# A language-model tower block on one NeuronCore: the part ahead of the scan, rearranged into 64 steps

## The chip, the cores and the metric

The kernel runs on one core of a Trainium2 chip. The time is that of the device for one execution, in microseconds (us). A core has a matrix engine (PE; its weight loads are shown as PEld), a vector engine (DVE), a scalar engine (ACT), GpSimd (POOL) and a queue engine (SP), and 16 DMA engines between device memory and the on-chip memories SBUF and PSUM (eight banks of 512 f32 for each of 128 partitions). Engines run their own instruction lists in order and wait for each other by semaphores.

## What is computed

4096 tokens (two sequences of 2048), width 512. Cut to what matters:

```python
probs = softmax(table, axis=1)                  # 168 x 512
h = probs[x]                                    # each token is one of 168 rows
xn = rmsnorm(layernorm(h)) * norm_w
x_inner, z = split(xn @ in_proj_w.T)            # 1024 + 1024
u = silu(causal_conv4(x_inner) + conv_b)        # per channel, along time
B, C, r = split(u @ x_proj_w.T)                 # 16 + 16 + 1
dt = softplus(r * dt_w + dt_b)
s[t] = exp(dt * A) * s[t-1] + (dt * u) * B      # 1024 channels x 16 states, the scan
y = (sum_n s * C + D * u) * silu(z)
h = h + y @ out_proj_w.T + layernorm(h)
g, up = lut[gate_idx], lut[up_idx]              # weights are indices into 16 values
h = h + (silu(xn2 @ g.T) * (xn2 @ up.T)) @ lut[down_idx].T
```

Since a token is one of 168 values, all up to in_proj is done once for 168 rows, and is then gathered per token by a matmul with a one-hot matrix. The f32 rows of x are split into three bf16 parts (`xpart`, rows 0 to 127, and `xpack`, the three parts of the 40 others stacked as 120 rows), so that this is exact.

## The kernel before

**Head.** The table is normalised on DVE, ACT and POOL, transposed on PE (L609) and multiplied with in_proj: 2 row tiles x 4 groups of 512 columns, four matmuls of f32 each (L620). ACT copies the banks (SiLU for z), DVE splits the x half in bf16 parts (L1021 to L1024), SP stores the rows of z and of the residual, and moves the parts of the 40 rows. Only after that does the first loop start.

**First loop, `Fori(0, NA)`, 8 iterations of 512 tokens (TA).** Two kinds of work share it. One is the path of x for 8 channel tiles (e): PE gathers 128 channels x (512 + 3) tokens into PSUM (`gather`, L646: four bf16 matmuls of 512 columns and four of 3, the halo of the convolution), ACT makes the first tap (L825), DVE the three others (L1059, reading PSUM), ACT the SiLU (L808), PE x_proj (L653, f32). At the end of an iteration PE spreads the dt row over the partitions (L675), ACT makes softplus as Relu plus ln(1 + exp(-|.|)) (L844, L846, L853, L858), DVE adds the two parts (L1076), SP and ACT store u, dt, B and C.

The other is the feed-forward weights: 33 tiles of 128x512 indices. For each of 16 values DVE makes one product (index == v) * lut[v] (L1042, `products`), and PE transposes its four 128x128 blocks and adds them up in a bank (L631, `weight_tile`); ACT copies the bank to `ffw` (L814). Four buffers `prod` hold the products between DVE and PE. Each iteration makes four tiles (WPC). The first has its 16 products spread over the 8 channel tiles (`beside`); the other three follow after the x path of the iteration. The 33rd tile comes after the loop.

**The scan.** 16 chunks (NB) of 256 tokens, 32 quads of 4 states each: POOL makes the input (L569), ACT the decays (L949), DVE the scan in PSUM (L1109) and the product with C (L1120), PE sums by transposes (L750), with out_proj and the feed-forward part of earlier chunks placed into the slots by `plan()`. SP loads channel tiles (`load_tile`) and B and C rows (L463, L470). Its buffers lie where those of the first loop lay, so SP waits until all stores of the loop have landed and all products are made, and loads only then.

The order of each engine's work is the order of its code.

## Time and profile before

| | us |
|---|---|
| median of 3 runs (lowest, highest) | 2504.29 (2503.29, 2504.78) |
| the profiled execution | 2504.09 |
| its span, first to last instruction | 2502.3 |
| busy in the span: PE, DVE, ACT, POOL | 2208.8, 2246.7, 1644.8, 1731.4 |
| granted TensorE clock, mean (1 is 2.4 GHz) | 0.933 |

A row of a view by line names the line of the kernel, the engine, the operation, what it writes and reads, and how often; then busy time, mean duration in ns, and the time for which its engine stood idle before it, with what ended that. In a timeline a row gives start and length in us, and in brackets the idle time before it. The records of neighbouring instructions of an engine can overlap, so the distance between starts, not the length, tells what an instruction costs in a row of them.

### The profile page before, as it was taken

What the parts mean: (1) busy time and instruction counts of PE and PEld (TensorE: products, weight loads), DVE (VectorE), ACT (ScalarE), POOL (GpSimd) and SP (SyncE); (2) the same over time, 40 slices, a digit from 0 to 9 for tenths busy, and PEclk for the clock granted to TensorE, in tenths of its full rate; (3) what the DMA queues carried; (4) which work ended last, traced back from release to release, by engine and by line L of the source; (5) the groups of instructions that cost most, each with busy time, mean ns of one, the idle gap of its engine ahead of it and who ended that gap; (6) DMA issues with size and microseconds to landing.
All of it is one profiled execution on the core that took longest, in us unless ns stands there. A gap on an engine that the chain in (4) does not pass through costs nothing.

```text
span 2502.3 us, 36164 instructions
## 1 busy us (share of the span) xinstructions
PE 2208.8 (88%) x11624; PEld 1597.5 (64%) x11624; DVE 2246.7 (90%) x2039; ACT 1644.8 (66%) x4323; POOL 1731.4 (69%) x1578
## 2 busy tenths in 40 slices
PE   4889999946699898989898999898998989898999
PEld 1566666645475767676666767585757676666756
DVE  2888889879999999999999999999999999999940
ACT  2666667745676767676776667676767676766632
POOL 0000000067889999999999998989999999999932
PEclk9899999965798999999999999999999999999999
DMA  4232333231222212131313131222212131313000
GB/s 135 68 124 89 97 120 94 92 143 43 84 70 64 95 47 92 48 102 34 102 38 110 39 102 51 85 68 72 89 55 89 51 102 35 102 34 114 22 13 13
DMA packets 90194, 189.35 MB, mean 76 GB/s; under 512 B 12236, under 2 KB 45644, under 8 KB 89532
## 3 DMA queue, kind: packets, MB, share of 16 engines
q1 hardware_dynamic: 58940, 136.66, 16.8%
q0 software_dynamic: 9216, 25.17, 4.4%
q10 hardware_dynamic: 21888, 25.69, 3.0%
q8 instruction: 73, 1.20, 0.2%
q14 instruction: 77, 0.63, 0.1%
HBM read 143.75 MB, written 43.50 MB: 75 GB/s over the span
## 4 chain that ended last, share of the span: by engine, by line
DVE 40%; PE 21%; POOL 20%; issue 15%; DMA 2%; ACT 1%; DVEq 0%; SPq 0%; POOLq 0%; ACTq 0%
DVE psum L1109 31%; POOL work L569 14%; PE psum L631 9%; DVE work L1120 5%; PE psum L646 3%; PE psum L653 3%; POOL work L552 2%; PE psum L728 2%; PE psum L722 2%; POOL work L555 1%; DMA work<-token_r,work 1%; PE psum L710 1%; DVE work L1076 1%; PE psum L620 1%; POOL work L536 1%
## 5 line engine op out<-in xcount | busy, mean ns | idle before, releaser
L569 POOL TENSOR_TENSOR work<-work 128x1024 f32<-128x1024 f32 x512 | 1226.5, 2400 | 36.5 <-DVE psum L1109 35.8
L1109 DVE TENSOR_TENSOR_SCAN psum<-psum,work 128x1024 f32<-128x1024 f32 x512 | 1171.4, 2288 | 11.7 <-POOL work L569 11.7
L949 ACT ACTIVATE psum<-work,small 128x255 f32<-128x255 f32 x2048 | 845.7, 458 | 0.0
L750 PE MATMUL psum<-ident,work 128*128 128x128 f32 x4096 | 595.3, 293 | 203.9 <-DVE work L1120 203.8
L750 PEld LDWEIGHTS psum<-ident,work 128*128 128x128 f32 x4096 | 497.3, 150 | 389.1 <-DVE work L1120 233.2
L1120 DVE TENSOR_TENSOR work<-psum,work 128x1024 f32<-128x1024 f32 x512 | 625.3, 1221 | 42.4 <-DVE psum L1109 0.5
L722 PE MATMUL psum<-work,ffw 128*128 128x256 f32 x2816 | 650.1, 379 | 0.8 <-ACT work L899 0.8
L722 PEld LDWEIGHTS psum<-work,ffw 128*128 128x128 f32 x2816 | 516.2, 190 | 67.2 <-issue 6.7
L536 POOL TENSOR_TENSOR work<-work 128x512 f32<-128x512 f32 x64 | 82.1, 1283 | 502.0 <-DMA work<-chan 502.0
L870 ACT ACTIVATE small<-psum 128x4 f32<-128x4 f32 x448 | 77.4, 173 | 446.8 <-DVE work L1120 445.8
L728 PE MATMUL psum<-ffw,work 128*128 128x512 f32 x704 | 323.4, 593 | 0.0
L1042 DVE TENSOR_SCALAR work<-work 128x512 f32<-128x512 int32 x528 | 233.9, 484 | 34.7 <-PE psum L631 34.4
L631 PE MATMUL psum<-ident,work 128*128 128x128 f32 x2112 | 259.2, 280 | 3.9 <-DVE work L1042 3.7
L631 PEld LDWEIGHTS psum<-ident,work 128*128 128x128 f32 x2112 | 236.3, 144 | 32.2 <-DVE work L1042 21.6
L710 PE MATMUL psum<-outw,work 128*128 128x512 f32 x512 | 251.6, 628 | 0.0
L728 PEld LDWEIGHTS psum<-ffw,work 128*128 128x128 f32 x704 | 124.9, 190 | 113.9 <-issue 113.8
L552 POOL TENSOR_TENSOR work<-work 128x256 f32<-128x256 f32 x176 | 128.5, 730 | 69.5 <-ACT work L908 68.3
L1059 DVE SCALAR_TENSOR_TENSOR work<-psum,work 128x512 f32<-128x512 f32 x192 | 142.6, 746 | 17.3 <-ACT work L825 13.1
L710 PEld LDWEIGHTS psum<-outw,work 128*128 128x128 f32 x512 | 98.5, 208 | 89.0 <-issue 89.0
L944 ACT ACTIVATE psum<-small 128x4 f32<-128x4 f32 x512 | 89.3, 174 | 87.7 <-DVE work L1120 62.7
L555 POOL TENSOR_TENSOR work<-work 128x256 f32<-128x256 f32 x176 | 128.2, 728 | 13.8
L580 POOL TENSOR_TENSOR work<-work,small 128x4 f32<-128x4 f32 x448 | 90.7, 202 | 64.8 <-POOL work L569 0.9
(94 smaller groups left out, 1502.1 us busy)
## 6 DMA issues: line engine op xcount, KB each, us to landing
work<-bc SPq DMA_DIRECT2D x128, 512.0 KB, 4.7
work<-chan SPq DMA_DIRECT2D x64, 512.0 KB, 3.4
chan<-work ACTq DMA_DIRECT2D x16, 1024.0 KB, 6.7
chan<-work SPq DMA_DIRECT2D x16, 1024.0 KB, 6.8
work<-widx SPq DMA_DIRECT2D x33, 256.0 KB, 2.7
out<-work ACTq DMA_DIRECT2D x32, 256.0 KB, 2.0
work<-in_wT SPq DMA_DIRECT2D x1, 4096.0 KB, 13.5
work<-ids_a SPq DMA_DIRECT2D x9, 257.5 KB, 8.0
```

The lines of the kernel that those rows point to most:

```text
L552: nc.gpsimd.tensor_tensor(g[:, 0, :], g[:, 0, :], g[:, 1, :], ALU.mult).then_inc(gate_x_up, 1)
L555: nc.gpsimd.tensor_tensor(mid[:, o, :], g[:, 0, :], th[o % 2], ALU.mult).then_inc(mid_ready, 1)
L569: ins = nc.gpsimd.tensor_tensor(dbu[at % ND], dtu[pair % 2][:, e % 2, :].rearrange("p (a t) -> p a t", a=1).broadcast_to([P, QN, TB]), b_r ...
L631: mm = nc.tensor.matmul(bank[:, P * c:P * c + P], prod[v % 4][:, P * c:P * c + P], ident[:], is_transpose=True, start=(v == 0 and c == 0), ...
L710: mm = nc.tensor.matmul(bank, yg[:, e, tt], outw[:, e, :], start=(e == 0), stop=(e == ET - 1))
L722: mm = nc.tensor.matmul(bank[:, TB * m:TB * m + TB], ffw[:, OT * m + n, P * d:P * d + P], xn2t[:, d, :], start=(d == 0), stop=(d == DK - 1))
L728: mm = nc.tensor.matmul(bank, mid[:, o, P * n:P * n + P], ffw[:, 2 * OT + o, :], start=(o == 0), stop=(o == OT - 1))
L750: mm = nc.tensor.matmul(p_yt[:, e % 2, b2, :], hc[at % NG][:, i, P * b2:P * b2 + P], ident[:], is_transpose=True, start=(q % QP == 0 and i ...
L949: nc.scalar.activation(hq[at % 2][:, i, 1:TB], tiles[pair % 2][:, e % 2, 0, 1:TB], ACT.Exp, scale=a_neg[:, n:n + 1]).then_inc(da_ready, 1)
L1042: nc.vector.tensor_scalar(prod[v % 4], widx_sb[t % 2], float(v), lut_sb[:, v:v + 1], ALU.is_equal, ALU.mult).then_inc(prod_ready, 1)
L1109: nc.vector.tensor_tensor_scan(h, h, dbu[at % ND].rearrange("p i t -> p (i t)"), 0.0, ALU.mult, ALU.add).then_inc(scanned, 1)
L1120: nc.vector.tensor_tensor(hc[at % NG], hq[at % 2], c_rep[:, QN * g:QN * g + QN, :], ALU.mult).then_inc(hc_ready, 1)
```

## The change

The head and the first loop are rewritten without a loop instruction, as 64 steps (8 blocks of 512 tokens x 8 channel tiles) and 8 more.

- Weight products are made for two tiles at once: one DVE instruction of 1024 elements and 8 transposes into two banks, 16 pairs. The 33rd tile (now the first) has 16 products of 512. From step 8 on each step has four such products; the ring `prod` has three buffers.
- The gather has no halo matmuls. ACT copies the gathered block to `xin` in SBUF, POOL moves the last three columns to its front for the next block (or clears them), and DVE reads the taps from there.
- The packed 40 rows are made by in_proj itself (its stationary operand holds these rows three times), so no DMA moves them. The rms norm's scale is computed from the variance, for both row tiles at once.
- The in_proj groups of z and the first tile run on PE inside steps 0 to 4; gathers start after the first half of x.
- Softplus of a block is spread over steps of the next one and a half blocks; its Exp and Ln share one table that is loaded by hand. dt goes to `dt_sb`.
- Buffers are laid out so that SP can load the first scan tiles, B and C before the last products are made; B and C have a buffer per group.
- The scan's own instructions are as before; the gather of silu(z) for chunk 0 is one slot later.

The core of the diff:

```diff
-WPC = (WTILES - 1) // NA
+STEPS = NA * ET
+WP = (WTILES - 1) // 2
+LEAD = 8
+RING = 3
...
+def items_by(s):
+
+    return min(WP * LUTN, max(0, 4 * (s + 1 - LEAD)))
+
+
+def items_of(s):
+
+    return range(items_by(s - 1), items_by(s))
...
-        relu = ra.cut([ET, TA])
-        ra.at = 16384
         xpart = ra.cut([3, DI], BF16)
         xpack = ra.cut([DI], BF16)
+        oha = [ra.cut([2, TA], BF16) for _ in range(2)]
+        xin = ra.cut([ET, TA + HALO])
+        prod = [ra.cut([2 * DM]) for _ in range(RING)]
+        widx_sb = [ra.cut([2 * DM], I32) for _ in range(2)]
+        acc = [ra.cut([TA]) for _ in range(3)]
+        pre = [ra.cut([TA]) for _ in range(2)]
+        idsa = ra.cut([TA], I32)
+        bcs = ra.cut([TA])
+        u_sb = ra.cut([ET, TA])
...
+            def load_pair(j):
+                if j >= 2:
+                    sp.wait_ge(prod_ready, LUTN * (j - 1))
+                sp.dma_start(widx_sb[j % 2].rearrange("p (a c) -> p a c", a=2),
+                             widx[2 * j + 1:2 * j + 3, :, :].rearrange("a p c -> p a c")
+                             ).then_inc(widx_loaded[j % 2], 16)
...
+            sp.dma_start(inw[:, 0], in_w[0]).then_inc(s_in[0], 16)
...
+            load_pair(0)
+            load_pair(1)
+            sp.wait_ge(full_b_ready, 2)
+            for t, r in VT:
+                sp.dma_start(token_r[P * t:P * t + r, :], full_b[0:r, t, :]).then_inc(token_stored, 16)
+            load_ids(1)
+            sp.dma_start(outw[:], out_wT.rearrange("(e p) d -> p e d", p=P)).then_inc(s_outw, 16)
+            sp.wait_ge(z_ready, 4)
+            for t, r in VT:
+                sp.dma_start(token_z[P * t:P * t + r, :], full_z[0:r, t, :]).then_inc(token_stored, 16)
+            sp.dma_start(token, ids_b.rearrange("c (b p) -> p (c b)", p=P), allow_slow_non_contiguous=True
+                         ).then_inc(token_loaded, 16)
...
+            for r in range(STEPS):
+                i, e = divmod(r, ET)
+                if r >= LEAD + 4 and (r - LEAD) % 4 == 0 and (r - LEAD) // 4 + 1 < WP:
+                    load_pair((r - LEAD) // 4 + 1)
+                if e == 5 and i + 2 < NA:
+                    load_ids(i + 2)
+                if e == 6:
+                    store_u(i, 0)
+                if i > 0:
+                    if e == 2:
+                        store_u(i - 1, 1)
+                    elif e == 3:
+                        store_bc(i - 1)
+                if i > 1 and e == 2:
+                    store_dt(i - 2)
...
+            def move_halo(s):
+                i, e = divmod(s, ET)
+                pool.wait_ge(conv_done, s + 1)
+                if (i + 1) * TA % SEQ == 0:
+                    nc.gpsimd.memset(xin[:, e, 0:HALO], 0.0).then_inc(halo_ready, 1)
+                else:
+                    nc.gpsimd.tensor_copy(xin[:, e, 0:HALO], xin[:, e, TA:TA + HALO]).then_inc(halo_ready, 1)
...
+            def in_proj_z(t, e):
+                pe.wait_ge(s_in[1], 16)
+                pe.wait_ge(x_split, (1, 3, 2, 4)[2 * t + e])
+                r = (P, V1)[t]
+                for c in range(DK):
+                    mm = nc.tensor.matmul(psum[0:r, 2 + 2 * e + t, :], xnt[:, c, P * t:P * t + r],
+                                          inw[:, 1, c, DM * e:DM * e + DM], start=(c == 0), stop=(c == DK - 1))
+                mm.then_inc(z_banked, 1)
...
+            def weight_item(g):
+                j, v = divmod(g, LUTN)
+                if v == 0:
+                    if j < 2:
+                        pe.wait_ge(z_ready, (3, 4)[j])
+                    else:
+                        pe.wait_ge(ffw_ready, j)
+                pe.wait_ge(prod_ready, g + 1)
+                for c in range(2 * DK):
+                    mm = nc.tensor.matmul(p_w[j % 2][:, P * c:P * c + P], prod[g % RING][:, P * c:P * c + P], ident[:],
+                                          is_transpose=True, start=(v == 0 and c % DK == 0),
+                                          stop=(v == LUTN - 1), skip_group_check=True)
+                mm.then_inc(prod_used, 1)
+
...
+            def gather(s):
+                i, e = divmod(s, ET)
                 if e == 0:
-                    pe.wait_ge(oha_ready, 2 * i + 4)
-
...
+                    pe.wait_ge(oha_ready, 2 * i + 2)
+                if i == 0 and e % 4 == 0:
+                    pe.wait_ge(x_split, e // 2 + 2)
+                if s >= 2:
...
                 w = [xpart[:, m, cols] for m in range(3)] + [xpack[0:3 * V1, cols]]
-                for lo, n in ((0, TA), (TA, HALO)):
...
+                for m in range(4):
+                    oh = oha[i % 2][:, 0, :] if m < 3 else oha[i % 2][0:3 * V1, 1, :]
+                    mm = nc.tensor.matmul(pg[s % 2], w[m], oh, start=(m == 0), stop=(m == 3))
                 mm.then_inc(gathered, 1)
...
+            in_proj_x(0, 0)
+            in_proj_x(1, 0)
+            in_proj_x(0, 1)
+            gather(0)
+            gather(1)
+            in_proj_x(1, 1)
+            for p in range(STEPS + LEAD):
+                if p + 2 < STEPS:
+                    gather(p + 2)
+                if p == 0:
+                    in_proj_z(0, 0)
+                elif p == 1:
+                    in_proj_z(1, 0)
+                elif p == 2:
+                    first_tile()
+                elif p == 3:
+                    in_proj_z(0, 1)
+                elif p == 4:
+                    in_proj_z(1, 1)
+                if p < STEPS:
+                    for g in items_of(p):
+                        weight_item(g)
+                if 0 <= p - 2 < STEPS:
+                    x_proj(p - 2)
+                if p >= ET + 2 and (p - 2) % ET == 0:
+                    spread_dt_row((p - 2) // ET - 1)
+                if p >= STEPS:
+                    for g in items_of(p):
+                        weight_item(g)
 
...
+            def first_tap(s):
+                i, e = divmod(s, ET)
+                act.wait_ge(gathered, s + 1)
+                if s >= ET:
+                    act.wait_ge(halo_ready, s - ET + 1)
+                else:
+                    act.wait_ge(s_const, 8)
+                if s >= 3:
+                    act.wait_ge(conv_done, s - 2)
+                nc.scalar.activation(xin[:, e, HALO:HALO + TA], pg[s % 2], ACT.Copy)
+                nc.scalar.activation(acc[s % 3], pg[s % 2], ACT.Identity, scale=cw[:, e, 3:4], bias=cb[:, e:e + 1]
+                                     ).then_inc(acc_ready, 1)
...
+            def silu(s):
+                i, e = divmod(s, ET)
+                act.wait_ge(conv_done, s + 1)
+                if i > 0:
+                    if e % 4 == 0:
+                        act.wait_ge(u_stored[e // 4], 16 * TPC * i)
+                    act.wait_ge(xp_done, s - ET + 1)
+                nc.scalar.activation(u_sb[:, e, :], pre[s % 2], ACT.Silu).then_inc(u_ready, 1)
...
+            def copy_weight_pair(j):
+                act.wait_ge(prod_used, LUTN * (j + 1))
+                if j == 4:
+                    act.wait_ge(token_stored, 64)
+                nc.scalar.activation(ffw[:, 2 * j + 1:2 * j + 3, :].rearrange("p a c -> p (a c)"), p_w[j % 2], ACT.Copy
+                                     ).then_inc(ffw_ready, 1)
...
-                    if e == 4:
-                        copy_weight_tile(i, 1)
+                    act.wait_ge(dtrow_done, i + 1)
+                    if i == 0:
+                        act.wait_ge(one_used, 1)
+                        act.wait_ge(x_split, 4)
+                    else:
+                        act.wait_ge(dt_stored, 16 * TPC * i)
+                nc.scalar.activation(soft[:, e, :], p_dt, ACT.Abs, scale=dtw[:, e:e + 1], bias=dtb[:, e:e + 1]
+                                     ).then_inc(abs_done, 1)
+                nc.scalar.activation(dt_sb[:, e, :], p_dt, ACT.Relu, scale=dtw[:, e:e + 1], bias=dtb[:, e:e + 1]
+                                     ).then_inc(relu_ready, 1)
+
...
+            def soft_part(i):
+                nc.scalar.preload_act_table_set("natural_log_exp_and_others")
...
+                    act.wait_ge(abs_done, ET * i + 4 * h + 4)
...
-                    act.wait_ge(exp_done, 2 * i + (h + 1))
+                    act.wait_ge(exp_done, 2 * i + h + 1)
                     nc.scalar.activation(s4, s4, ACT.Ln, bias=1.0).then_inc(soft_ready, 1)
-                copy_weight_tile(i, 3)
...
+            for p in range(STEPS + LEAD + 1):
+                if p < STEPS:
+                    first_tap(p)
+                if 2 <= p < STEPS + 2:
+                    silu(p - 2)
...
+                    silu_of_z(3, 1, 1)
+                if p >= ET + 3 and (p - 3) % ET == 0:
+                    copy_bc((p - 3) // ET - 1)
+                if p >= ET + 4 and p % ET >= 4:
+                    for e in range(2 * (p % ET - 4), 2 * (p % ET - 4) + 2):
+                        abs_and_relu(p // ET - 1, e)
+                if p >= 2 * ET and p % ET == 0:
+                    soft_part(p // ET - 2)
+                if p >= LEAD + 5 and (p - LEAD - 1) % 4 == 0:
+                    copy_weight_pair((p - LEAD - 1) // 4 - 1)
+            copy_weight_pair(WP - 1)
...
+            def weight_item(g):
+                j, v = divmod(g, LUTN)
+                if g < RING:
+                    dve.wait_ge(one_used, 1)
+                else:
+                    dve.wait_ge(prod_used, g - RING + 1)
+                dve.wait_ge(widx_loaded[j % 2], 16 * (j // 2 + 1))
+                nc.vector.tensor_scalar(prod[g % RING], widx_sb[j % 2], float(v), lut_sb[:, v:v + 1], ALU.is_equal,
+                                        ALU.mult).then_inc(prod_ready, 1)
...
+            def add_soft_part(i):
+                for h in range(2):
+                    d4 = dt_sb[:, 4 * h:4 * h + 4, :]
+                    dve.wait_ge(relu_ready, ET * i + 4 * h + 4)
+                    dve.wait_ge(soft_ready, 2 * i + h + 1)
+                    nc.vector.tensor_tensor(d4, d4, soft[:, 4 * h:4 * h + 4, :], ALU.add).then_inc(dt_ready, 1)
+
+            def conv(s, items):
+                i, e = divmod(s, ET)
+                dve.wait_ge(acc_ready, s + 1)
+                if s >= 2:
+                    dve.wait_ge(u_ready, s - 1)
+                for m in (2, 1, 0):
+                    src = acc[s % 3]
+                    ins = nc.vector.scalar_tensor_tensor(
+                        out=(pre[s % 2] if m == 0 else src), in0=xin[:, e, m:m + TA], scalar=cw[:, e, m:m + 1],
+                        in1=src, op0=ALU.mult, op1=ALU.add)
+                    if m:
+                        ins.then_inc(tap, 1)
+                        for g in items[2 - m:3 - m]:
+                            weight_item(g)
+                        dve.wait_ge(tap, 2 * s + 3 - m)
+                    else:
+                        ins.then_inc(conv_done, 1)
+                for g in items[2:]:
+                    weight_item(g)
+
...
-                for h in range(2):
-                    dve.wait_ge(relu_ready, ET * i + (ET + 4 * h + 4))
-                    dve.wait_ge(soft_ready, 2 * i + (h + 1))
-                    r4 = relu[:, 4 * h:4 * h + 4, :]
-                    nc.vector.tensor_tensor(r4, r4, soft[:, 4 * h:4 * h + 4, :], ALU.add).then_inc(dt_ready, 1)
-            products(NA, 0)
-
+            dve.wait_ge(s_lut, 16)
+            dve.wait_ge(one_loaded, 16)
+            for v in range(LUTN):
+                nc.vector.tensor_scalar(prod_one[v], widx_one, float(v), lut_sb[:, v:v + 1], ALU.is_equal, ALU.mult
+                                        ).then_inc(one_ready, 1)
+            split_all_rows(0)
+            split_packed_rows(0)
+            split_all_rows(1)
+            for s in range(STEPS):
+                i, e = divmod(s, ET)
+                conv(s, items_of(s))
+                if s == 0:
+                    split_packed_rows(1)
+                if e == 4 and i + 1 < NA:
+                    onehots(i + 1)
+                if e == 1 and i >= 2:
+                    add_soft_part(i - 2)
+            for s in range(STEPS, STEPS + LEAD):
+                if s == STEPS + 1:
+                    add_soft_part(NA - 2)
+                for g in items_of(s):
+                    weight_item(g)
+            add_soft_part(NA - 1)
 
 
```

## Rows read from the trace of the kernel before

**Rows 1.** Windows by stage: stretch, length, busy per engine, clock, DMA share, GB/s.

```profile
122.50:176.70 54.20, 48.18 (x338) 34.09 (x338) 48.42 (x93) 36.87 (x46) 0.00 (x0) 0.94 0.32 103
...
522.50:2410.00 1887.50, 1689.84 (x8470) 1247.69 (x8471) 1828.67 (x1236) 1315.74 (x3890) 1702.51 (x1530) 0.93 0.23 70
```

**Rows 2.** Chain of waits, 0 to 600 us, the first gather: start, us, what.

```profile
65.75 1.98 PE psum L646 x8
```

**Rows 3.** Timeline of DVE at the join: start, us, engine, line; idle before.

```profile
522.51 2.30 DVE L1109 TENSOR_TENSOR_SCAN psum<-psum,work 128x1024 f32<-128x1024 f32 x1 [10.26 <-POOL work L569]
...
527.57 2.30 DVE L1109 TENSOR_TENSOR_SCAN psum<-psum,work 128x1024 f32<-128x1024 f32 x1 [1.42 <-POOL work L569]
```

**Rows 4.** Chain of waits by line, 0 to 522.5 us.

```profile
by line: PE psum L631 45.0%; PE psum L646 14.4%; PE psum L653 12.4%; DVE work L1076 5.8%; PE psum L620 5.6%; issue 3.3%; DVE work L1059 2.4%; PE psum L675 1.6%; DMA work<-ids_a 0.9%; DMA work<-chan 0.8%; DVE work L1042 0.6%; DMA work<-table
```

**Rows 5.** Timeline of DVE in one iteration of the first loop.

```profile
122.50 0.75 DVE L1059 SCALAR_TENSOR_TENSOR work<-psum,work 128x512 f32<-128x512 f32 x1
123.16 0.48 DVE L1042 TENSOR_SCALAR work<-work 128x512 f32<-128x512 int32 x1
...
156.91 8.27 DVE L1042 TENSOR_SCALAR work<-work 128x512 f32<-128x512 int32 x20
...
172.31 4.49 DVE L1076 TENSOR_TENSOR work<-work 128x2048 f32<-128x2048 f32 x2
176.72 0.75 DVE L1059 SCALAR_TENSOR_TENSOR work<-psum,work 128x512 f32<-128x512 f32 x1
```

**Rows 6.** Waits of 118 to 176 us: who waited for whom, us, times, longest.

```profile
PE psum L646 <- DVE work L1059: 6.0, 1, 6.0
...
DVE work L1042 <- PE psum L631: 4.2, 3, 1.9
```

**Rows 7.** Windows of 3 us in the same iteration, columns as in rows 1.

```profile
125.50:128.50 3.00, 3.00 (x14) 1.90 (x15) 2.88 (x6) 2.95 (x4) 0.00 (x0) 0.50 1.03 346
...
158.50:161.50 3.00, 3.00 (x30) 3.00 (x29) 3.00 (x9) 3.00 (x6) 0.00 (x0) 1.00 0.00 0
```

**Rows 8.** Chain of waits, 118 to 180 us: start, us, engine, line, instructions.

```profile
139.15 1.05 PE psum L646 x8
140.20 0.93 PE psum L631 x8
141.14 0.98 PE psum L653 x2
...
157.45 7.21 PE psum L631 x64
```

**Rows 9.** DVE groups by line and shape: busy us, mean ns, idle before.

```profile
L1120 DVE TENSOR_TENSOR work<-psum,work 128x1024 f32<-128x1024 f32 x512 | 625.3, 1221 | 42.4 <-DVE psum L1109 0.5
L1042 DVE TENSOR_SCALAR work<-work 128x512 f32<-128x512 int32 x528 | 233.9, 484 | 34.7 <-PE psum L631 34.4
...
L1022 DVE TENSOR_TENSOR work<-work 128x1024 f32<-128x1024 f32 x1 | 1.2, 1226 | 0.0
...
L1023 DVE CAST work<-work 128x1024 bf16<-128x1024 f32 x1 | 0.7, 693 | 0.0
L999 DVE TENSOR_TENSOR work<-work 128x512 f32<-128x512 f32 x1 | 0.7, 692 | 0.0
```

**Rows 10.** Timeline of ACT in the same iteration.

```profile
152.75 0.77 ACT L846 ACTIVATE work<-psum,work 128x512 f32<-128x512 f32 x1
153.41 0.78 ACT L844 ACTIVATE work<-psum,work 128x512 f32<-128x512 f32 x1
...
163.39 1.28 ACT L853 ACT_TABLE_LOAD   x1
164.69 3.72 ACT L853 ACTIVATE work<-work 128x2048 f32<-128x2048 f32 x2
```

**Rows 11.** Timeline of the head, in_proj on PE.

```profile
20.56 29.31 PE L620 MATMUL psum<-work 128*128 128x512 f32 x64 [1.46 <-ACT work L781]
```

**Rows 12.** The page, DMA issues: KB each, median us to landing.

```profile
chan<-work SPq DMA_DIRECT2D x16, 1024.0 KB, 6.8
```

619 lines of the change are left out of this document (301 added, 318 removed).

## The prediction

> **What bounds the kernel now.** The busy shares of the whole span mix stages with different limits, so start with the windows by stage [rows 1]. There are four stretches: a head, up to the first gather on PE at 65.75 us [rows 2]; eight iterations of the first loop, of which one, 122.50 to 176.72 (54.2 us) [rows 5], is shown; a join; and the scan, whose first instruction starts at 522.51 [rows 3]. In the scan DVE is busy 1828.7 of 1887.5 us [rows 1], and the change leaves its instructions alone. All of the gain must be found ahead of 522.5.
>
> What ends last there is told by the chain of waits of that stretch [rows 4]: the transposes of L631 are 45% of it, gathers (L646) 14.4%, x_proj (L653) 12.4%, DVE's dt addition (L1076) 5.8%. So PE carries the chain through the loop, except where the dt addition (172.31 to 176.72) [rows 5] holds up the taps that free PE's next bank. PE then waits 6.0 us [rows 6] and restarts at a granted clock of 0.50, the lower level (1.2 GHz) [rows 7]. Pieces of the chain give PE's prices [rows 8]: a gather 1.05 us, 8 transposes 0.93, an x_proj 0.98, and in a long run 64 transposes in 7.21, that is 0.1127 each.
>
> DVE's prices must be taken from start to start, since its records overlap [rows 5]: a tap (L1059) starts 0.66 before the next product, 20 products take 8.27 (0.41 each), two dt additions 4.41.
>
> **The change, part by part.**
>
> *Products for two tiles.* 528 products of 512 elements become 16 of 512 and 256 of 1024. A short one's record is 484 ns [rows 9]; one of 1024 isn't in the trace. Above, two short ones are 968; below, a CAST of 1024 takes 693, with the same single source. L999 and L1022 (692 ns for 512 elements, 1226 for 1024) give a fixed part of 158; CAST less that is 535 for 1024, so 268 for 512. I take 484 + 268 = 752 ns, nearest to the CAST row, and 0.41 + 0.27 = 0.68 us from start to start. 256 of them cost 174 us where 512 halves cost 210: DVE gains 36. The transposes stay 2112, so PE gains nothing here.
>
> The Trainium skill, page VectorE: DVE Perf Modes, section The perf-mode tier table, has one-source fp32 operations in SBUF run at twice the rate of two-source ones. The CAST row agrees (535 against 1068 for 1024).
>
> *Halo in SBUF.* Each of 66 gathers loses four 3-column matmuls: I take 0.12 of its 1.05 us (from nothing to a fifth; only their place in the chain is known), so 0.93. ACT gets a copy of 512 elements per step, POOL 56 tiny moves that nobody reads for five steps, so they hide. The taps read SBUF instead of PSUM: 1024 elements take 1226 ns from SBUF (L1022), 1221 from PSUM (L1120) [rows 9], so nothing.
>
> *Interleaving.* A step has a gather, four pairs of 8 transposes each and an x_proj. PE: 0.93 + 32 x 0.1127 + 0.03 for the switch + 0.98 = 5.55, and an eighth of a dt row (an x_proj's shape): 5.67 us. DVE: 3 x 0.66 + 4 x 0.68 + 4.41/8 + 0.1 for one-hots = 5.35. PE is later by 0.3, so DVE keeps its ring of three full; three products (2.7 us of PE) with the next gather and x_proj (1.9) cover the dt addition of 4.4. The 6 us of waiting and the low clock behind them go; if that cover failed PE would lose up to 6 us in each of eight blocks again. Eight steps cost 45.4 where an iteration cost 54.2. ACT had 36.9 us busy per iteration [rows 1]; 8 copies (4.8) come, two table loads (2.6) go: 39 of 45, no bound. Its longest block, Exp and Ln of 128x4096 behind a table load, is 1.28 + 2 x 3.72 [rows 10] = 8.7 us. The taps have two steps in hand, 11.3, so it hides; 2.6 us more would show.
>
> *Head.* Four z groups of in_proj, the last x group and the first tile's transposes move from the head (or from the loop) behind the first gathers; the rms chain loses four wide DVE steps and half of POOL's. I put the first in_proj matmul at 15 us where it was 20.56 (13 to 18). Eight groups took 29.31 [rows 11], 3.66 each: three groups end at 26. DVE comes to the first tile's 16 products at about 16.3 (an estimate), makes them in 6.6, splits two banks (8 x 0.69) and ends near 28.5. The first gather starts there, not at 65.75. In the first eight steps PE has one x and four z groups (18.3), 64 transposes (7.2), ten gathers (9.3) and six x_proj (5.9): 40.7, so the first pair starts at 69. SP's 8 us issue of the token ids moves to 60 us, where its next load isn't due.
>
> *Rest of PE.* 54 gathers x 0.93 = 50.2, 2048 transposes x 0.1127 = 230.8, 58 x_proj x 0.98 = 56.8, 8 dt rows 7.8: 345.6. With 5 us for unequal steps PE ends at 420.
>
> *Join.* The first scan tiles load before the products end, so DVE's wait of 10.26 us [rows 3] goes. What is late next is ACT. The last tap ends some 34 us before PE does, at 386. Block 6's dt additions end 8 us later and their store takes 6.8 [rows 12]; only then may Relu overwrite that buffer, at +16. 16 Abs and Relu, 0.66 apart (10.6) [rows 10], a pair copy (1.0), and 8.7 for table, Exp and Ln: +36.3. The last pair copy and four decays cost 3.2: the first scan starts at +39.5, 426. PE's own end plus 3.2 is 423, so the two chains end almost together. SP has more loads queued ahead of its last stores; ACT asks for these only some 25 us into the scan.
>
> **Sum.** From its first scan the kernel took 2502.3 - 522.5 = 1979.8. The second scan waited 1.42 for POOL [rows 3], whose product is now ready: 426 + 1979.8 - 1.4 = 2404.4 us of span. The profiled execution took 2504.09, 1.8 over its span, and the median is 0.2 above it, 2504.29: 2406.4, say 2407.
>
> **Rivals.** (a) PE and DVE hold each other up: the ring is three where it was four, and with a tap between them the first products come 1.34 us apart, over PE's 0.90. At 0.5 more per step, 56 steps cost 28: 2435. For it: DVE waits 4.2 us for PE in one iteration [rows 6]. Against it: 20 products in a row without a wait. (b) A 1024-element product costs twice a short one in fact, 0.88 from start to start: DVE's step is 6.15, 2433. Against it: the CAST row. (c) PE overlaps better than the chain shows, and DVE's 5.35 sets the step: 18 less, 2389. (d) Slower than before: hand-over in series, where each pair waits for 8 transposes (0.93) and a product (0.75). Four pairs then take 6.7 and the step, with taps and dt addition, 9.4: 3.7 more, 56 times, 207: 2614. From a step of 7.4 us on (97 us over 56) the change loses. Against it: the ring of three.
> (e) The clock falls though PE is never idle. From 158.5 to 161.5 PE did nothing but transposes, at clock 1.00 [rows 7]. At the lower level each would cost twice 0.1127: 231 us more, 2638. The Trainium skill, TensorE: Matmul & The Clock Gate, Part 4: PE-mode transpose, says that transposes don't count as busy time for the clock. The trace doesn't agree.
>
> **Chances.** Forecast 0.66 (2393 to 2422), (a) 0.15, (b) 0.04, (c) 0.10, (d) 0.03, (e) 0.01, and 0.01 that something unnamed eats the gain. The range reaches from (c) to (a): 2385 to 2440. Within 0.2% (5 us, about what a measurement of this kernel can tell from no change) lies only the unnamed case, above it (d) and (e): faster 0.95, same 0.01, slower 0.04.
>
> **What would show it.** Head: first gather near 28, first pair near 69. Steps: gathers 5.7 us apart, DVE with small waits for transposes, PE with no wait of several us, clock 1.00 throughout. Product record about 752 ns. Join: first scan at 415 to 440, DVE waiting there for ACT. Scan: 1978 us from its first instruction. It would be wrong if PE waits inside steps for products or taps, if ACT's block of 8.7 us shows as a wait of DVE, or if the scan itself changes length.

## The result: 2428.5 us, inside the range, 21 us above the forecast

| | before | after |
|---|---|---|
| median (us), runs side by side | 2504.53 of 4 | 2428.47 of 4 (2427.11 to 2429.70) |
| ratio, 95% interval | | 0.9694 (0.9680 to 0.9708) |
| span of the profiled execution | 2502.3 | 2425.3 |
| first scan instruction at | 522.51 | 448.25 |
| from there to the end of the span | 1979.8 | 1977.05 |

The change gained 76 us where 97 were forecast. The time is inside the stated range (2385 to 2440), but above the 2393 to 2422 that the forecast's own case had, and nearer to rival (a), 2435, than to 2407. The spans differ by 77.0: 74.3 of it lie ahead of the first scan, where the forecast had 96.5, and 2.7 behind it. So the miss must be looked for ahead of 448 us, in the three parts that the prediction had: head, steps, join.

The page of the changed kernel, its first lines and the groups that answer to [rows 9]:

```profile
span 2425.3 us, 33906 instructions
...
PE 2178.5 (90%) x11323; PEld 1588.1 (65%) x11352; DVE 2210.1 (91%) x1783; ACT 1640.4 (68%) x4349; POOL 1780.6 (73%) x1631
...
PEclk9999999656999999999999999999999999999999
...
L614 POOL COPY work<-work 128x3 f32<-128x3 f32 x48 | 45.4, 950 | 246.7 <-DVE work L1246 246.7
L1229 DVE TENSOR_SCALAR work<-work 128x1024 f32<-128x1024 int32 x256 | 189.7, 748 | 40.1 <-PE psum L773 37.3
...
L1246 DVE SCALAR_TENSOR_TENSOR work<-work 128x512 f32<-128x512 f32 x192 | 143.1, 746 | 22.3 <-ACT work L974 21.7
```

L1229 is the product for two tiles: 748 ns, forecast 752. It waits for PE's transposes (L773), 37.3 us in all; L1246, the taps, waits 21.7 us for ACT's SiLU (L974), which the forecast did not have: 15.0 of them before the first pair, where PE has hardly a gap, and 6.7 in the six blocks measured below.

**Head.** A window, and PE's timeline at the first gather and the first pair (columns: start, length, engine, line, what, how often, idle time before it):

```profile
28.00:69.00 41.00, 40.03 (x162) 18.09 (x162) 24.79 (x37) 21.42 (x36) 3.06 (x8) 1.00 0.23 56
```

```profile
14.26 12.55 PE L741 MATMUL psum<-ffw,work 128*128 128x512 f32 x24 [0.72 <-ACT work L941]
26.84 1.89 PE L790 MATMUL psum<-work 128*128 128x512 bf16 x8
...
68.17 1.06 PE L773 MATMUL psum<-ident,work 128*128 128x128 f32 x8 [0.76 <-DVE work L1229]
```

In_proj starts at 14.3 (forecast 15), the first gather at 26.8 (28), the first pair at 68.2 (69). PE is busy 40.0 of the 41 us between. The head came as forecast.

**Steps.** The dt row (L809) comes once per block, so it measures the blocks. Its starts, with PE's waits around two of them:

```profile
84.49 1.12 PE L809 MATMUL psum<-work 33*128 33x512 f32 x2
...
127.10 5.38 PE L773 MATMUL psum<-ident,work 128*128 128x128 f32 x32 [2.39 <-DVE work L1229]
...
224.26 1.09 PE L773 MATMUL psum<-ident,work 128*128 128x128 f32 x8 [2.39 <-DVE work L1229]
225.59 1.09 PE L773 MATMUL psum<-ident,work 128*128 128x128 f32 x8 [0.23 <-DVE work L1229]
226.92 1.97 PE L773 MATMUL psum<-ident,work 128*128 128x128 f32 x16 [0.23 <-DVE work L1229]
...
229.79 1.12 PE L809 MATMUL psum<-work 33*128 33x512 f32 x2
277.92 1.12 PE L809 MATMUL psum<-work 33*128 33x512 f32 x2
...
376.12 1.12 PE L809 MATMUL psum<-work 33*128 33x512 f32 x2
```

From 84.49 to 376.12 are six blocks, 291.6 us, mean 48.6 (from 229.79 to 277.92: 48.13). The forecast had 45.4 each, 272.4. Each of the six has one wait of 2.4 to 2.5 us for a product, behind the dt addition. Behind it the products come 1.33 us apart (224.26, 225.59, 226.92), and PE waits 0.23 for each of two. A step without an addition or a dt row takes 5.445 us (two gathers are 10.89 apart). To compare with it is the forecast's 5.55; its 5.67 holds an eighth of a dt row besides, and with that the measured step is 5.58.

DVE around the wait at 224.26:

```profile
217.07 1.41 DVE L1229 TENSOR_SCALAR work<-work 128x1024 f32<-128x1024 int32 x2
218.40 4.49 DVE L1237 TENSOR_TENSOR work<-work 128x2048 f32<-128x2048 f32 x2
222.80 0.75 DVE L1246 SCALAR_TENSOR_TENSOR work<-work 128x512 f32<-128x512 f32 x1
223.46 0.75 DVE L1229 TENSOR_SCALAR work<-work 128x1024 f32<-128x1024 int32 x1
```

The first row is two products, the second from 217.73 on. DVE is no further ahead by then for two reasons: in each step before it has waited 0.72 us for PE to free one of three buffers, and in this step 1.1 us for ACT's SiLU (at 213.75). At 217.73 PE has some 2.1 us of transposes left, then x_proj (0.98) and the next gather (about 1): 4.1. The next product ends at 224.2, 6.5 us after 217.73: 0.67 up to the addition, the addition 4.40, one tap 0.66, the product itself 0.75. The difference is the wait of 2.4.

**Join.** From the end of the last tap (398.7, forecast 386) to the first scan pass 49.5 us, forecast 39.5. DVE, then POOL, then ACT:

```profile
405.40 7.71 DVE L1237 TENSOR_TENSOR work<-work 128x2048 f32<-128x2048 f32 x2
...
441.69 6.63 DVE L1237 TENSOR_TENSOR work<-work 128x2048 f32<-128x2048 f32 x2 [1.98 <-ACT work L1022]
448.25 2.28 DVE L1313 TENSOR_TENSOR_SCAN psum<-psum,work 128x1024 f32<-128x1024 f32 x1
```

```profile
404.99 1.64 POOL L656 TENSOR_TENSOR work<-work 128x512 f32<-128x512 f32 x1 [53.62 <-DMA work<-chan]
406.77 4.20 POOL L691 TENSOR_TENSOR work<-work 128x1024 f32<-128x1024 f32 x1
441.63 2.34 POOL L691 TENSOR_TENSOR work<-work 128x1024 f32<-128x1024 f32 x1 [30.66 <-PE psum L773]
```

```profile
423.04 0.78 ACT L1008 ACTIVATE work<-psum,work 128x512 f32<-128x512 f32 x1 [14.12 <-DMA chan<-work]
```

The same two additions take 7.71 and 6.63 us here, 4.49 in the steps. Both times POOL makes scan inputs beside them, and its product of 4.20 us takes 2.34 elsewhere. L1008 is Abs; the first one stands with the first Relu (L1010) behind one wait, so its start is that of the Relus. It comes 24.3 us behind the last tap, forecast 16, and waits 14.1 us for the store of dt. PE ends at 441.6, where the forecast had 420: it too waits 5.54 us here for the product behind the longer addition. In the chain of waits (start, length, what) the store is one piece:

```profile
413.55 9.40 DMA chan<-work
```

It took 9.40 us, where I had taken 6.8 from [rows 12]. SP had issued the loads of the first scan tiles, B and C ahead of it, and the DMA engines are full meanwhile (DMA share 1.09, 383 GB/s); from 422 us on, when the store has landed, they are nearly idle:

```profile
414.00:420.00 6.00, 6.00 (x34) 5.44 (x34) 3.94 (x6) 0.00 (x0) 0.00 (x0) 0.70 1.09 383
```

### The profile page after: what moved, and what is told of

Same layout as the page of the kernel before. It is cut to its first block, busy times and chain, and to the rows that moved or that the text cites. A ratio compares the mean times of both kernels' runs of the same rounds, so it can differ in the third digit from the quotient of the medians.

```text
span 2425.3 us, 33906 instructions
## 1 busy us (share of the span) xinstructions
PE 2178.5 (90%) x11323; PEld 1588.1 (65%) x11352; DVE 2210.1 (91%) x1783; ACT 1640.4 (68%) x4349; POOL 1780.6 (73%) x1631
## 3 DMA queue, kind: packets, MB, share of 16 engines
q1 hardware_dynamic: 76454, 153.44, 19.2%
## 4 chain that ended last, share of the span: by engine, by line
DVE 48%; issue 19%; PE 16%; POOL 10%; ACT 4%; DMA 2%; DVEq 0%; POOLq 0%; SPq 0%; ACTq 0%
DVE psum L1313 38%; POOL work L691 7%; DVE work L1326 6%; PE psum L773 4%; PE psum L869 2%; PE psum L887 2%; PE psum L881 2%; DMA work<-token_r,work 1%; DVE work L1237 1%; PE psum L800 1%; PE psum L790 1%; ACT work L1018 1%; DVE work L1246 1%; PE psum L909 1%; POOL work L672 1%
## 5 line engine op out<-in xcount | busy, mean ns | idle before, releaser
L909 PE MATMUL psum<-ident,work 128*128 128x128 f32 x4096 | 595.7, 293 | 200.1 <-DVE work L1326 200.0
L773 PE MATMUL psum<-ident,work 128*128 128x128 f32 x2048 | 242.8, 278 | 22.8 <-DVE work L1229 22.8
L773 PEld LDWEIGHTS psum<-ident,work 128*128 128x128 f32 x2048 | 233.1, 144 | 41.8 <-DVE work L1229 30.4
L614 POOL COPY work<-work 128x3 f32<-128x3 f32 x48 | 45.4, 950 | 246.7 <-DVE work L1246 246.7
L1229 DVE TENSOR_SCALAR work<-work 128x1024 f32<-128x1024 int32 x256 | 189.7, 748 | 40.1 <-PE psum L773 37.3
L1246 DVE SCALAR_TENSOR_TENSOR work<-work 128x512 f32<-128x512 f32 x192 | 143.1, 746 | 22.3 <-ACT work L974 21.7
```

Source lines behind the costliest of these rows:

```text
L773: mm = nc.tensor.matmul(p_w[j % 2][:, P * c:P * c + P], prod[g % RING][:, P * c:P * c + P], ident[:], is_transpose=True, start=(v == 0 and ...
L909: mm = nc.tensor.matmul(p_yt[:, e % 2, b2, :], hc[at % NG][:, i, P * b2:P * b2 + P], ident[:], is_transpose=True, start=(q % QP == 0 and i ...
L1229: nc.vector.tensor_scalar(prod[g % RING], widx_sb[j % 2], float(v), lut_sb[:, v:v + 1], ALU.is_equal, ALU.mult).then_inc(prod_ready, 1)
L1246: ins = nc.vector.scalar_tensor_tensor(out=(pre[s % 2] if m == 0 else src), in0=xin[:, e, m:m + TA], scalar=cw[:, e, m:m + 1], in1=src, op ...
```

## The experiments

All were timed beside runs of the kernel before (medians 2502.57 to 2503.59). The same instruction can have a line number a few higher in their traces (L1239 for L1237). "Six blocks" is the time from the first to the seventh dt row, 291.6 in the changed kernel.

**First question: is the wait in the steps, or the join, the larger part of the miss?** Six kernels, each the changed one with one part edited.

`e1_add_halves`, the two halves of the dt addition behind steps 1 and 2 in place of both behind 1:

```diff
-                if e == 1 and i >= 2:
-                    add_soft_part(i - 2)
+                if e in (1, 2) and i >= 2:
+                    add_soft_part(i - 2, (e - 1,))
```

> The two instructions of a block's dt addition (2.2 us each) go behind steps 1 and 2 of a block instead of both behind step 1. Theory A (the step rate is PE's 5.45 us; a whole addition, the next tap and the next product, 5.8 us, outlast the work that PE has in hand, some 4.1, and PE loses 2.4 to 3.5 us in each of six blocks): a half with tap and product takes 3.6 us and is covered, a block falls from 48.1 to some 44.6 to 45.2 us and the time by 17 to 21 us, to 2408 to 2412. Rival (the excess of 2.7 us per block over the forecast comes from the step itself, from the ring or from ACT): the block keeps 48.1 and the time 2428.

Measured 2446.96, ratio 0.9772 (0.9756 to 0.9788): 18.5 us slower than the changed kernel, which neither side expected. Six blocks took 308.2. Its timelines of ACT and DVE, and its waits from 85 to 394:

```profile
220.21 1.28 ACT L974 ACT_TABLE_LOAD   x1
...
244.63 0.78 ACT L1008 ACTIVATE work<-psum,work 128x512 f32<-128x512 f32 x1 [11.38 <-DMA chan<-work]
```

```profile
222.23 0.75 DVE L1246 SCALAR_TENSOR_TENSOR work<-work 128x512 f32<-128x512 f32 x1 [5.08 <-ACT work L974]
```

```profile
ACT work L1008 <- DMA chan<-work: 55.5, 5, 11.4
```

The trace tells how; no further run took this apart. The store of dt can be issued only after the second half, which now comes a step later; the Relu of the next block (with the Abs of L1008 ahead of it), which writes the same buffer, waits up to 11.4 us for it, Exp and Ln come later, the SiLU behind them too, and the taps wait 5 us for the SiLU. The halves did shorten what they were meant to shorten, but a later end of the addition feeds back through the buffer.

`e5_add_halves_early` does the same the other way round, halves behind steps 0 and 1, so that the store leaves no later than before:

```diff
-                if e == 1 and i >= 2:
-                    add_soft_part(i - 2)
+                if e < 2 and i >= 2:
+                    add_soft_part(i - 2, (e,))
```

> The halves of a block's dt addition stand behind steps 0 and 1 (before: both behind step 1), so the last half is ready as early as now and the store that Relu waits for starts no later. Theory A (addition not covered): each half is covered, and DVE's first half falls into its present wait of 1.1 us for ACT: blocks of 44.6 to 46 us, the time 2408 to 2416. Rival C (ACT's Exp and Ln block, through the SiLU that the tap of step 1 waits for, sets the block's length by itself): blocks stay near 48.1, the time 2424 to 2428.

Measured 2416.97, 0.9658 (0.9642 to 0.9674): 11.5 under the changed kernel. Six blocks took 281.6, 46.94 each, and PE's waits there are 0.23 and 0.28 us. A block is still 2.3 us longer than without any addition (e6, next), since behind each half, in two steps of a block, the products come 1.3 us apart. Between e1 and e5 lie 30 us, for one step of difference in where half an addition stands.

`e6_no_addition` prices the addition whole (one column of each 512 is added, the rest left out):

```diff
-                    nc.vector.tensor_tensor(d4, d4, soft[:, 4 * h:4 * h + 4, :], ALU.add).then_inc(dt_ready, 1)
+                    nc.vector.tensor_tensor(d4[:, :, 0:1], d4[:, :, 0:1], soft[:, 4 * h:4 * h + 4, 0:1], ALU.add
+                                            ).then_inc(dt_ready, 1)
```

> The dt additions take one column of each 512 only; the rest of the addition is left out. Theory A: PE never waits for a product after an addition, a block is eight steps of 5.45 and a dt row, 44.6 us: six blocks save 21 us, and the join 5 to 10 us by shorter additions on ACT's chain: 2398 to 2407. Rival C: blocks stay above 47 us, and only the join shortens: 2418 to 2424.

Measured 2401.63, 0.9595 (0.9579 to 0.9611): 26.8 under the changed kernel. Its window over the six blocks:

```profile
84.42:352.14 267.72, 263.89 (x1814) 194.25 (x1837) 232.23 (x361) 221.70 (x294) 29.13 (x45) 1.00 0.38 125
```

Six blocks of 44.62, which is eight steps of 5.445 and a dt row. So the addition costs 291.6 - 267.7 = 23.9 us in the steps: some 3.5 per block and 2.8 more in the four blocks that are longer than 48.13. In three of those the granted clock falls behind PE's wait, toward the lower level (0.50, 1.2 GHz): it is 0.58 on average in the 3 us shown here. The 32 transposes at 127.10 take 5.38 us, those of a step without a wait 3.66. Behind the three other waits of that length it stays at 1.00.

```profile
127.00:130.00 3.00, 2.90 (x15) 2.80 (x16) 3.00 (x6) 0.63 (x1) 0.91 (x1) 0.58 1.03 338
```

`e3_ring_of_four` gives the ring back its fourth buffer, taken from the space of the scan's inputs; POOL then makes the first of these later:

```diff
-RING = 3
+RING = 4
...
-        prod = [ra.cut([2 * DM]) for _ in range(RING)]
+        prod = [ra.cut([2 * DM]) for _ in range(3)] + [work[:, 1536:2560]]
...
-                elif at == 1:
+                elif at < 2:
                     pool.wait_ge(prod_used, LUTN * WP)
```

> Four buffers of 1024 words between DVE and PE in place of three. Theory A: PE has one more product (0.9 us) in hand when an addition begins, so each of six blocks loses 0.9 us less: 5 us, 2423. The steps stay at 5.45. Rival (a ring of three holds DVE and PE up in every step): steps fall below 5.45, by up to 0.2 us, and the time by 10 us or more.

Measured 2425.32, 0.9687 (0.9671 to 0.9703): 3 under the changed kernel, less than the interval is wide. Six blocks took 291.6, not shorter at all. The ring alone was not what held the steps:

```profile
213.61 0.75 DVE L1246 SCALAR_TENSOR_TENSOR work<-work 128x512 f32<-128x512 f32 x1 [3.22 <-ACT work L974]
```

DVE could run a product further ahead, but a tap ahead of the addition waits 3.2 us for ACT's SiLU, which stands behind Exp, Ln and the load of its own table. (In the changed kernel that wait is 1.1 us; what DVE there waits for buffers, it waits here for the SiLU.) What e3 gained came at the join, where the additions took 5.57 and 4.49.

`e8_three_pre` takes that wait away with a third buffer between the taps and the SiLU:

```diff
-        pre = [ra.cut([TA]) for _ in range(2)]
+        pre = [ra.cut([TA]) for _ in range(2)] + [work[:, 2560:3072]]
...
-                if s >= 2:
-                    dve.wait_ge(u_ready, s - 1)
+                if s >= 3:
+                    dve.wait_ge(u_ready, s - 2)
```

> Three buffers for the convolved block in place of two, so that the taps of a step no longer wait for the SiLU of two steps before. If that wait (1.1 us at step 1 of each block, 3.2 with a ring of four) costs DVE its lead: each block 0.5 to 1.1 us less, 2421 to 2425. If it costs nothing because PE has the same work left either way: 2428, with DVE's wait moved to PE's transposes.

Measured 2421.01, 0.9677 (0.9660 to 0.9693): 7.5 under the changed kernel. Six blocks took 288.2; the last four are 47.75 each, PE's wait 2.01 in place of 2.39, and no tap waits for the SiLU.

`e7_no_exp_ln` (Exp and Ln of one column of each 512, the rest left out) takes the wait away at its source:

```diff
-                    nc.scalar.activation(s4, s4, ACT.Exp, scale=-1.0).then_inc(exp_done, 1)
+                    nc.scalar.activation(s4[:, :, 0:1], s4[:, :, 0:1], ACT.Exp, scale=-1.0).then_inc(exp_done, 1)
...
-                    nc.scalar.activation(s4, s4, ACT.Ln, bias=1.0).then_inc(soft_ready, 1)
+                    nc.scalar.activation(s4[:, :, 0:1], s4[:, :, 0:1], ACT.Ln, bias=1.0).then_inc(soft_ready, 1)
```

> Exp and Ln of softplus take one column of each 512 only; the rest is left out. Theory A with C as its second half (ACT's block cuts DVE's lead over PE to nothing just before the addition): DVE keeps a full ring, and PE's wait of 2.4 us falls to 0.5 to 1.7 but does not go: blocks of 46 to 47.5, six blocks save 4 to 12 us, the join 3 to 4 (PE's end is next): 2412 to 2421. Rival C alone: blocks of 44.6, 2403. Theory A alone: blocks of 48.1, 2424.

Measured 2420.74, 0.9675 (0.9659 to 0.9691), six blocks 288.0; PE's wait is 2.01, as in e8 (0.5 to 1.7 were expected). So ACT's block, which the forecast hid for nothing, costs 3.6 us in the steps (291.6 - 288.0), and a third buffer buys back nearly all of it.

**Second question: the join.** `e2_pool_after_adds` holds POOL's first scan inputs back until the additions are through:

```diff
+            pool.wait_ge(dt_ready, 2 * NA - 2)
             dt_times_u(0)
...
                 elif at == 1:
                     pool.wait_ge(prod_used, LUTN * WP)
+                    pool.wait_ge(dt_ready, 2 * NA)
```

> POOL makes its first dt x u and its second scan input only after DVE's dt additions of blocks 6 and 7. Theory B (these POOL products and DVE's additions slow each other: the two instructions took 7.7 and 6.6 us at the join, 4.4 elsewhere): the additions take 4.4 again, the store of block 6 starts 3.3 us earlier, the first scan comes 3 to 5.5 us earlier, 2423 to 2426. Rival (the additions were long for another reason): no change in them, and the time 2428 or up to 2 more, as POOL's first inputs come later.

Measured 2426.94, 0.9689 (0.9673 to 0.9706).

```profile
407.04 4.49 DVE L1239 TENSOR_TENSOR work<-work 128x2048 f32<-128x2048 f32 x2
...
424.61 0.78 ACT L1010 ACTIVATE work<-psum,work 128x512 f32<-128x512 f32 x1 [14.05 <-DMA chan<-work]
...
443.28 4.49 DVE L1239 TENSOR_TENSOR work<-work 128x2048 f32<-128x2048 f32 x2 [4.30 <-ACT work L1024]
447.69 2.29 DVE L1315 TENSOR_TENSOR_SCAN psum<-psum,work 128x1024 f32<-128x1024 f32 x1
```

Both additions are back at 4.49 us: what lengthened them is POOL's work beside them, that is shown. From the end of the last tap (400.35) to the first scan pass 47.3 us, 2.2 less than in the changed kernel. The median is 1.5 lower, less than the interval is wide. The 5.4 us taken out of the two additions are thus not the 10 us of the join, and only the second one counts. The first pair ends 3.2 us sooner behind the last tap, yet ACT's first Abs comes 24.26 us behind that tap, where it came 24.32: the store of dt now takes 12.57 us for 9.40. The whole gain lies behind the Abs (23.1 us to the first scan for 25.2). POOL's inputs come later (the third scan waits 0.58 for one).

**Third question: what is each part of the change worth?** `e4_products_of_512` makes each pair in two instructions again, all else as changed:

```diff
-                nc.vector.tensor_scalar(prod[g % RING], widx_sb[j % 2], float(v), lut_sb[:, v:v + 1], ALU.is_equal,
-                                        ALU.mult).then_inc(prod_ready, 1)
+                for a in range(2):
+                    half = slice(DM * a, DM * a + DM)
+                    ins = nc.vector.tensor_scalar(prod[g % RING][:, half], widx_sb[j % 2][:, half], float(v),
+                                                  lut_sb[:, v:v + 1], ALU.is_equal, ALU.mult)
+                ins.then_inc(prod_ready, 1)
```

> Each product for two tiles as two instructions of 512 elements; all else as in the changed kernel. Theory A (PE sets the step, DVE has 0.7 us to spare in each): DVE's step grows by 4 x 0.13, from 4.7 to 5.3 us, still under 5.45, and a block's DVE work, 47.3 us, still under 48.1: 0 to 6 us more, 2428 to 2434. Rival (the wider product is what gives the gain): 256 x 0.13 = 34 us more, 2462.

Measured 2434.74, 0.9723 (0.9707 to 0.9739): 6.3 above the changed kernel. Six blocks took 296.5, 4.8 more. Its row of the products:

```profile
L1231 DVE TENSOR_SCALAR work<-work 128x512 f32<-128x512 int32 x512 | 222.1, 483 | 16.2 <-PE psum L773 16.0
```

DVE spends 222.1 us on them in place of 189.7, and its waits for PE fall from 37.3 to 16.0 in turn: most of the added work filled waits.

`e11_halo_matmuls_back` gives each gather its 3-column matmuls back (into the same bank, overwritten):

```diff
+                for m in range(4):
+                    oh = oha[i % 2][:, 0, 0:HALO] if m < 3 else oha[i % 2][0:3 * V1, 1, 0:HALO]
+                    nc.tensor.matmul(pg[s % 2][:, 0:HALO], w[m], oh, start=(m == 0), stop=(m == 3))
```

> The changed kernel with four 3-column matmuls put back ahead of each gather's four wide ones (their result is overwritten). Forecast price: 0.12 us per gather on PE, 56 gathers in the steps that PE bounds: 6 to 7 us, 2435. Rival (the small ones hide behind weight loads): 2428 to 2430. Rival (exposed weight loads, 0.1 each): up to 0.4 per gather, 2450.

Measured 2431.88, 0.9718 (0.9702 to 0.9735), 3.4 above the changed kernel; the interval is as wide, so the trace must price it.

```profile
216.85 0.25 PE L790 MATMUL psum<-work 128*128 128x3 bf16 x4
216.96 1.03 PE L793 MATMUL psum<-work 128*128 128x512 bf16 x4
...
222.40 0.25 PE L790 MATMUL psum<-work 128*128 128x3 bf16 x4
```

The step is 5.55 us in place of 5.445: 0.11 per gather, forecast 0.12. A block grows by 0.39 only, since PE's wait behind the addition shrinks from 2.39 to 1.97: PE comes later to a product that is late anyway.

**Fourth question: do the causes add up?** `e9_halves_ring_pre_pool` puts together the early halves, the ring of four, the third buffer and the later POOL (the edits of e5, e3, e8 and e2, with `dt_ready` asked for at the first two inputs).

> Halves of the addition behind steps 0 and 1, a ring of four, three pre buffers, and POOL's first inputs behind the additions of blocks 6 and 7. With halves alone a block took 46.9 us, without any addition 44.6. Theory A with DVE's lead restored: a half with its tap and product (3.6 us) is now covered (4.1 + 0.9 us), blocks of 44.6 to 45.5: 8 to 14 us under the 2417 of halves alone, 1 to 3 more from the join: 2401 to 2409. Rival (the lead at that place is cut by ACT's table load and SiLU whatever the buffers): blocks of 46.5 or more, 2413 to 2416.

Measured 2402.90, 0.9600 (0.9584 to 0.9616): 25.6 under the changed kernel. Its window over the six blocks, and its first scan:

```profile
84.47:353.31 268.84, 268.84 (x1837) 194.11 (x1836) 254.32 (x359) 221.62 (x294) 65.30 (x47) 1.00 0.38 124
```

```profile
424.59 2.30 DVE L1315 TENSOR_TENSOR_SCAN psum<-psum,work 128x1024 f32<-128x1024 f32 x1 [2.54 <-POOL work L692]
```

PE is busy throughout the six blocks, at clock 1.00, with the whole addition on DVE: that is the cover which the forecast had assumed. The steps are 22.8 us shorter than those of the changed kernel. The scan now waits 2.54 us for POOL.

`e10_with_half_stores` also stores each half of dt when it is added, so that the first Relu waits for the first half only. A second edit, not shown here, puts the two halves of block 6's addition behind steps 64 and 65 in place of both behind 65:

```diff
-            def store_dt(i):
-                sp.wait_ge(dt_ready, 2 * i + 2)
+            def store_dt(i, h):
+                sp.wait_ge(dt_ready, 2 * i + h + 1)
...
-                    else:
-                        act.wait_ge(dt_stored, 16 * TPC * i)
+                if e % 4 == 0 and i > 0:
+                    act.wait_ge(dt_stored[e // 4], 16 * TPC * i)
```

> As the kernel with halves, ring of four, three pre buffers and POOL behind, and dt stored by halves: Relu of channel tiles 0 to 3 waits only for the first half's store, and block 6 is added behind steps 64 and 65. Theory D (at the join ACT's wait for the store, 14.1 us in the changed kernel, sets the first scan): that wait falls by 5 to 8 us, and the first scan comes earlier until PE's end sets it: 2 to 5 us less than without. Rival (PE's end sets it already): the same time within 1 us.

Measured 2400.35, 0.9590 (0.9574 to 0.9606). Its four runs, 2399.8 to 2400.5, lie below those of e9, 2402.4 to 2404.2, made on the same chip. At the join ACT waits 9.27 us for the store where e9 waits 12.77, and the first scan starts 2.7 earlier (421.87). Steps as in e9. So the store does stand in the join's chain; the gain is that of both edits together.

`e12_first_input_early` lets POOL make the first scan input ahead of the last additions again (only the second waits for them):

```diff
                     pool.wait_ge(prod_used, LUTN * WP)
-                    pool.wait_ge(dt_ready, 2 * NA)
+                    if at == 1:
+                        pool.wait_ge(dt_ready, 2 * NA)
```

> As the kernel with half stores, but POOL's first scan input waits for PE's last transposes only and not for the additions of block 7, beside which it will now run. In the kernel with half stores the first scan waited 2.54 us for it. Theory B (POOL's product and DVE's addition slow each other): DVE's two additions take 5.5 to 6.6 us instead of 4.5, so 0.5 to 1.5 us are left of the gain: 2399 to 2400. Rival (no contention): the whole wait goes, 2397.8.

Measured 2397.62, 0.9580 (0.9564 to 0.9596), the fastest version here: 31 us under the changed kernel, 106 under the kernel before.

```profile
413.98 5.65 DVE L1242 TENSOR_TENSOR work<-work 128x2048 f32<-128x2048 f32 x2 [3.93 <-ACT work L1027]
419.56 2.28 DVE L1318 TENSOR_TENSOR_SCAN psum<-psum,work 128x1024 f32<-128x1024 f32 x1
```

The addition gives 1.2 us to POOL (5.65 where e10 has 4.50) and the wait of 2.54 is gone. The time came out at what the rival had said (2397.8), but the rival's reason, no contention, falls with that row; the additions also began 0.85 us sooner than in e10.

## Why the prediction was right, and where it was wrong

**Right, and in part by luck.** Costs that the forecast had at nothing or too small, 23.9 us for the addition in the steps and 10.0 at the join, were partly repaid by what it had too large, 13.0 in all (steps, head, scan, rounding; worked out below). That left 20.9 us of miss, inside a range that reached up to rival (a). Two of the three signs by which the prediction would call itself wrong came: PE waits inside steps for products, and ACT's block shows as a wait of DVE.

Right were: what bounds the steps (PE, with DVE a little earlier), the product of 1024 (748 ns for 752), the halo (0.11 for 0.12), the head (each of three dates within 1.2 us), the scan from its first instruction (1977.1 for 1978.4), and that the last stretch waits for ACT. Rival (b), a product that costs twice a short one, falls with the row of L1229. Rival (a) has a pace that the trace shows, 1.33 us between the first products, but only behind an addition, when the ring is empty. Other steps take 5.445 us, and a ring of four alone shortened nothing (e3), so its 0.5 us in each of 56 steps did not come. Rival (c) would have needed steps of 5.35 set by DVE; they are shorter than my 5.67, 5.58 with their share of the dt row, but PE sets them. Rival (d) falls: PE waits for at most three of a block's 32 pairs. Rival (e) falls with a window of the changed kernel in which PE did nothing but transposes for 20 us, at the upper level (2.4 GHz):

```profile
421.00:441.00 20.00, 20.00 (x186) 20.00 (x185) 15.82 (x21) 17.93 (x21) 0.00 (x0) 1.00 0.04 12
```

The Trainium skill (TensorE: Matmul & The Clock Gate, Part 4: PE-mode transpose) says that transposes don't count as busy time for the clock in the usual way; this window, at 1.00, doesn't agree. In the steps the clock fell only behind waits of PE, as at 127.10.

**Wrong: the cover of the dt addition.** The step of the sum was "three products (2.7 us of PE) with the next gather and x_proj (1.9) cover the dt addition of 4.4". It counted three full products from the moment the addition starts. But when the last of the three starts, PE is well into its step, with 2.1 us of transposes left; and against the cover stands not the addition alone but all from that start to the end of the next product, 6.5 us. Cover 4.1 against 6.5 is the wait of 2.4 in the trace. With two small waits behind it (0.23 each), the restart and the lower clock, the addition cost 23.9 us over six blocks (e6), where the forecast had nothing. The prediction named this failure ("if that cover failed PE would lose up to 6 us in each of eight blocks"), gave it no case of its own, and so had no price for half a failure. e9 shows a set of edits that gives the cover: halves, a fourth buffer and a tap that doesn't wait. Halves alone leave 281.6 - 267.7 = 13.9 us (e5); which of the two buffers closes that gap was not run apart.

**Wrong in the other direction: PE's step.** 5.55 without the dt row was forecast and 5.445 measured. With the dt row that is 0.78 less per block without the addition (44.62 for 45.4), or 4.7 us over six. It is the transposes that were over-priced, 32 of them and the switch at 3.64:

```profile
383.66 3.50 PE psum L773 x32
```

This is from the chain of waits, as the forecast's prices were; the gather stands there at 0.97 for 0.93, x_proj at 0.98 as forecast. So six blocks came out at 291.6 for 272.4, 19.2 too long; the other steps up to the last tap took 38.9 for 44.6 (the forecast's allowance of 5 us for unequal steps was hardly used), the head 0.8 less: 19.2 - 5.7 - 0.8 = 12.7, the distance between 386 and 398.7.

**Wrong: "Exp and Ln ... hides".** The block of 8.7 us was right (its rows are as [rows 10]), but the SiLU behind it needs its own table back, 1.28 us more, and one copy and one first tap stand between:

```profile
254.98 3.70 ACT L1022 ACTIVATE work<-work 128x2048 f32<-128x2048 f32 x2
258.58 0.59 ACT L963 ACTIVATE work<-psum 128x512 f32<-128x512 f32 x1
259.05 0.78 ACT L964 ACTIVATE work<-psum,work 128x512 f32<-128x512 f32 x1
259.85 1.28 ACT L974 ACT_TABLE_LOAD   x1
261.14 0.63 ACT L974 ACTIVATE work<-work 128x512 f32<-128x512 f32 x1
```

From the end of Ln (258.7) to that of the SiLU (261.8) pass 3.1 us, over the 2.6 of which the prediction said that they "would show", and it shows: 1.1 us of DVE's wait per block, 3.6 us of time in all (e7).

**Wrong: the join, 49.5 us for 39.5.** Up to the first Abs and Relu 24.3 for 16. By their dates the last additions but one start 3.1 us later behind the tap than I had them (DVE makes five products first and then waits 2.1 for a buffer), take 3.3 longer beside POOL, and from their end to the Abs pass 9.9 us where I had 8. But e2 takes the 3.3 out and the Abs comes no sooner. So the term that failed is the store's landing: I priced it alone, at 6.8, and it stood behind loads that had the DMA engines full. That these loads set when it lands fits both kernels; no run moved the loads alone. From the Abs to the scan 25.2 for 23.5: the last addition, 6.63 us beside POOL, ends after ACT's decays and sets the start. This part was taken out alone (e2, 2.1 us). Storing by halves, with block 6's first half added a step earlier, gained 2.7 (e10 against e9). That the additions start 3.1 later is read from the trace only.

So 12.7 us of head and steps and 10.0 of join, less 1.3 of a shorter scan and 0.5 that the forecast had rounded up (386 + 39.5 to 426), are the 20.9 between the spans, 2425.3 and 2404.4. And of the gain of 76, the pairing as such is worth 6 (e4) and the halo 3 (e11). The rest comes from the order of the work, with head and steps filled and the loads ahead of the scan, which no run here took apart further. By the dates of the two traces, the first gather comes 38.9 us sooner (26.84 for 65.75), and from there to the first scan pass 421.4 us for 456.8, though five of the eight in_proj groups now lie behind the first gather.

## What to carry to other kernels

Count the cover of a long instruction from the start of the last product made ahead of it, not from the size of the ring, and set against it everything up to the end of the next product; then look at which other wait (here a SiLU behind a table load) keeps the engine from running ahead at all. When an instruction is moved to a later step, follow its result: the store behind it, and who waits to write its buffer again; half an addition moved by one step cost 18.5 us one way and gained 11.5 the other. A store that is issued behind queued loads may land no sooner when the work ahead of it is made shorter (e2). A part that is cheaper for an engine with idle time is worth little, and a cost put on an engine that waits is partly repaid by a shorter wait.
